# The wide cross attention as one pipeline of sixteen steps over four samples

## The chip, the cores and the metric

One core of a Trainium2 chip runs the whole network in one launch. The metric is device time in microseconds (us). TensorE is called PE, VectorE DVE, ScalarE ACT, GpSimd POOL and SyncE, which issues the transfers here, SP.

## The reference, cut to what matters

The network has four layers on x of shape (4 samples, 512 tokens, 128). The change concerns the second attention of layer 1, from 512 queries to 77 context rows of 64 values, with 16 heads of 32 ("wide"), and the feed-forward part behind it:

```python
xn, yn = _ln(x, lnx_g, lnx_b), _ln(y, lny_g, lny_b)
q = jnp.einsum('bsc,hcd->bhsd', xn, wq)
k = jnp.einsum('btc,hcd->bhtd', yn, wk)
v = jnp.einsum('btc,hcd->bhtd', yn, wv)
a = jax.nn.softmax(jnp.einsum('bhsd,bhtd->bhst', q, k) * D ** (-0.5), axis=-1)
o = jnp.einsum('bhst,bhtd->bhsd', a, v)
...
x_out = x + o @ li1_w + li1_b
h = jax.nn.gelu(_ln(x_out, ln3_g, ln3_b) @ li2_w + li2_b, approximate=False)
return x_out + h @ li3_w + li3_b
```

## The kernel before, in words

Each engine's program is written out by hand in the order in which it runs, block after block, with semaphores between engines and a barrier at the end of a block. A `Ring` is a few PSUM banks used in turn: PE waits in `fill` until the bank's last reader has freed it. Every query and key is kept as a high and a low part (`product`, lines 334 to 338: three products of 128x512), so that float32 precision comes out of three fast products.

The wide attention runs as two blocks, `block_wide_half(core, 0)` and `(core, 1)` (lines 2622 to 2717), each for two samples. A half has three stretches:

- the lead-in: keys (L778) and values (L2642) from the context, layer norm and turning of x (L297, L315, L321, L327), query projections (L336 to L338). The parts of keys and queries are written to DRAM (L827, L832) and read back in another layout, four heads side by side (L848, L867), by SP;
- eight steps, one per sample and group of four heads. For step n the first pass of scores (L926, 16 products of 78 columns) gives the maxima (L937, L947, L948); PE turns these (L957), ACT copies the turned row (L966), DVE copies it three times more (L973), and the second pass (L986) with the negated maximum as an extra row goes through the exponential on ACT (L996). Sums and values (both L1021) follow a step later, then the inverse of the sums on ACT (L1060 to L1063), a Newton step on POOL (L1071 to L1075) and the division on DVE (L1083). Step i looks two steps ahead with its first pass and one ahead with the turned maxima;
- the tail (`Tail`, lines 1842 to 1950): the product with li1 (L1864), layer norm, turning, li2 (three products for each of four tiles), gelu on ACT (L1914), li3 (L1902), and the last sum (L2705). Only the first sample's L1864 stands inside the steps.

`sm` and `rs`, the sums and their inverse, have one buffer each: `scalar_inverse` waits until the step before has been divided:

```python
        if k:
            a.wait_ge(self.b.O.free, k)
        a.activation(self.t.sm[:, :], bank, ACT.Copy)
```

In the trace the second half's tiles begin with w1b, the first's with w1a. The self attention before it (`block_self`, tiles s_) is one pipeline over four samples already, with its tails inside.

Of the kernel before, what the change touches and what calls it, by code (L numbers as in the profile page):

```python
# [16 lines left out]
P = 128  # L17
B, T, D = 4, 512, 128
NT = T // P
PAIR = 4  # L20
# [29 lines left out]
A_AT, E_AT = SPLIT["a1q"][0], SPLIT["eg"][0]  # L50
# [67 lines left out]
class Core:  # L118


    def __init__(self, nc, io, ctx):
# [29 lines left out]
        self.kw = nc.dram_tensor("k_scratch_wide", (PAIR, 2, DH, H, NKE), F32).ap()  # L151
        self.mem_a = ctx.enter_context(ExitStack())
        self.wa = [self.sb(self.mem_a)("w_attn_" + k, [P, E_AT - A_AT], F32R) for k in ("lo", "hi")]
# [14 lines left out]
    def W(self, name, hi, a=0, b=None):  # L168
        s, w = SPLIT[name]
        parts, at = (self.wsmall, A_AT - s if name == "M" else 0) if s < A_AT or name == "M" else \  # L170
            (self.wa, -A_AT) if s < E_AT else (self.we, -E_AT)
        s += at
        return parts[hi][:, s + a:s + (w if b is None else b)]
# [488 lines left out]
class Attention:  # L662

    def __init__(self, b, name, kind, t, scale, wq, bq, wk, bk):
        self.b, self.core, self.name, self.kind, self.t, self.scale = b, b.core, name, kind, t, scale
        self.wq, self.bq, self.wk, self.bk = wq, bq, wk, bk  # L680
        self.own = kind == "self"
        self.narrow = kind == "narrow"
        self.wide = kind == "wide"
        self.nkt = NT if self.own else 1
        self.keys = P if self.own else NK
        self.slots = 3 if self.own else 8 if self.narrow else 4
        self.steps = [(u, m) for u in range(HALF) for m in range(4)]
        self.units = len(self.steps) * self.nkt
        self.tiles = 1 if self.narrow else 4
        self.out_unit = 4 * self.nkt + (3 if self.own else 2)  # L690

        self.items = [(u, kind, m) for u in range(HALF) for m in range(self.tiles) for kind in (0, 1)]
        if not self.own:
            self.items.sort(key=lambda item: -item[1])
        self.s_hi = b.sem("a_hi")
        self.s_out = [b.sem(f"a_out{i}") for i in range(4)]
        self.s_kout = b.sem("a_kout")
        self.s_q = [b.sem(f"a_q{i}") for i in range(self.slots)]
        self.s_k = [b.sem(f"a_k{u}") for u in range(HALF)]
        self.s_kb = b.sem("a_kb")  # L700
        self.s_nm = b.sem("a_nm")
        self.s_mr = b.sem("a_mr")
        self.s_pm = b.sem("a_pm")
        self.s_pv = b.sem("a_pv")
        self.s_rs = b.sem("a_rs")
        self.s_nw = b.sem("a_nw")

    def last_of_unit(self, i):

        n, kt = divmod(i, self.nkt)  # L710
        return kt == self.nkt - 1 and (not self.narrow or self.steps[n][1] == 3)

    def sums(self, n):
        u, m = self.steps[n]
        return (self.name, "sum", u) if self.narrow else (self.name, "sum", u, m)

    def wait_pv(self, eng, i):

        if self.last_of_unit(i):
            self.b.O.read(eng, self.sums(i // self.nkt))  # L720
        else:
            eng.wait_ge(self.s_pv, sum(not self.last_of_unit(j) for j in range(i + 1)))

    def head(self, m, lane):
        return 4 * lane + m if self.narrow else 4 * m + lane

    def n_keys(self, kind):
        return T if (self.own or not kind) else NKE

    def q(self, n):  # L730

        slot = n % self.slots
        if self.narrow:
            return self.t.qs[:, slot // 4, slot % 4, :].unsqueeze(1)
# [2931 lines left out]
```

## Time and profile before

| what | value |
|---|---|
| median of 3 runs | 1487.2 us (1487.03 to 1489.21) |
| the profiled execution: its own time | 1487.99 us |
| its span, first to last instruction | 1486.1 us |
| mean granted TensorE clock | 0.845 |
| PE, DVE, ACT, POOL busy | 79%, 64%, 44%, 23% |

Read it so: the span is 1.9 us shorter than the execution's own time, and the execution lies 0.8 us above the median. The two wide halves run from 800.7 to 1096.2 us of the span. Busy shares are averages over all blocks and say little about one of them; what counts is the stretch.

### The profile page before, as it was taken

How to read it: one execution, taken by the hardware profiler on the slowest of the kernel's cores; microseconds unless marked ns; L12 is line 12 of the kernel's file. 1: busy time of each engine (PE TensorE's matmuls, PEld its weight loads, DVE VectorE, ACT ScalarE, POOL GpSimd, SP SyncE). 2: the span in 40 equal slices, each digit the busy share in tenths (PEclk: the TensorE clock that was granted, in tenths of full speed). 3: DMA queues.
4: the chain of work that ended last, by engine and by line, in shares of the span. 5: the costliest groups of instructions: out<-in, count | busy, mean ns of one | idle time of the engine just before them, and what ended most of it. 6: DMA issues, size and time to landing. Idle time of an engine off the chain costs nothing. (4 is left out here: it accounts for less than half of the span.)

```text
span 1486.1 us, 19361 instructions
## 1 busy us (share of the span) xinstructions
PE 1178.0 (79%) x6812; PEld 759.1 (51%) x6812; DVE 946.7 (64%) x2349; ACT 651.6 (44%) x1062; POOL 340.7 (23%) x293
## 2 busy tenths in 40 slices
PE   5687899975988988989874695569559997696885
PEld 4343787863444544444443553455346775474434
DVE  2763788996778668656633663466456656666745
ACT  2364645551566555555642253335332312332661
POOL 1320300000235334333441133113320001003112
PEclk8599899996899998999996567766789997696995
DMA  5210200007344433435000830083010000001101
GB/s 177 62 42 7 82 1 1 1 1 196 101 115 112 114 86 95 106 85 128 1 1 13 228 86 1 13 229 86 1 48 1 1 1 1 13 1 43 35 22 29
DMA packets 55502, 87.83 MB, mean 59 GB/s; under 512 B 14135, under 2 KB 19199, under 8 KB 55023
## 3 DMA queue, kind: packets, MB, share of 16 engines
q1 hardware_dynamic: 55407, 86.60, 21.7%
q8 instruction: 55, 0.90, 0.3%
q14 instruction: 40, 0.33, 0.1%
HBM read 51.84 MB, written 27.49 MB: 53 GB/s over the span
## 5 line engine op out<-in xcount | busy, mean ns | idle before, releaser
L2470 DVE TENSOR_REDUCE s_score_max<-banks 128x1 f32<-128x512 f32 x256 | 166.7, 685 | 85.1 <-PE banks L2129 84.6
L2325 ACT ACTIVATE s_weights<-banks 128x512 f32<-128x512 f32 x256 | 141.3, 595 | 130.7 <-PE banks L2147 130.1
L2129 PE MATMUL banks<-s_k_stack,s_q_stack 96*128 96x512 f32 x256 | 117.8, 471 | 38.2 <-DVE s_score_max L2470 21.3
L2426 POOL TENSOR_TENSOR s_masked<-s_weights,consts 128x512 f32<-128x512 f32 x64 | 82.1, 1283 | 233.5 <-ACT s_weights L2325 233.4
L2147 PE MATMUL banks<-s_q_stack,s_k_stack 104*128 104x512 f32 x256 | 117.6, 465 | 9.1 <-ACT s_weights L2325 4.2
L385 POOL TENSOR_TENSOR rstd<-var_eps,consts 128x4 f32<-128x4 f32 x28 | 29.4, 1050 | 305.3 <-DVE var_eps L379 304.8
L2147 PEld LDWEIGHTS banks<-s_q_stack,s_k_stack 104*128 104x128 f32 x256 | 50.4, 199 | 83.2 <-ACT s_weights L2325 55.7
L2129 PEld LDWEIGHTS banks<-s_k_stack,s_q_stack 96*128 96x128 f32 x256 | 54.2, 213 | 67.8 <-DVE s_score_max L2470 40.2
L1658 ACT ACTIVATE e_gate_silu<-e_gate_clipped 128x512 f32<-128x512 f32 x64 | 40.4, 631 | 70.3 <-DVE e_gate_clipped L1724 70.3
L1579 PEld LDWEIGHTS banks<-e_w,e_hidden 128*128 128x128 f32 x512 | 66.3, 192 | 7.9 <-issue 1.8
L2152 PE MATMUL banks<-s_weights,consts 128*32 128x512 f32 x512 | 69.9, 619 | 0.3 <-ACT s_inv_sums L2332 0.3
L1579 PE MATMUL banks<-e_w,e_hidden 128*128 128x128 f32 x512 | 68.6, 278 | 1.8 <-DVE e_hidden L1735 1.8
L1990 POOL TENSOR_TENSOR rstd<-var_eps,consts 128x4 f32<-128x4 f32 x16 | 16.2, 1014 | 205.3 <-DVE var_eps L1982 155.1
L1569 PE MATMUL banks<-normT_hi,e_w_hi 128*128 128x512 f32 x128 | 57.6, 450 | 3.8 <-ACT e_value L1660 2.2
L399 PE MATMUL banks<-consts,x_norm 128*128 128x128 f32 x112 | 25.5, 372 | 41.1 <-DVE x_norm L391 35.9
L1724 DVE TENSOR_SCALAR e_gate_clipped<-banks,cols 128x512 f32<-128x512 f32 x64 | 47.8, 747 | 14.8 <-PE banks L1571 14.7
L2860 ACT ACTIVATE e_gate_silu<-banks 128x512 f32<-128x512 f32 x36 | 21.6, 599 | 78.4 <-PE banks L338 78.4
L1571 PE MATMUL banks<-normT_hi,e_w_lo 128*128 128x512 f32 x128 | 52.3, 409 | 0.0
L1570 PE MATMUL banks<-normT_lo,e_w_hi 128*128 128x512 f32 x128 | 52.1, 407 | 0.0
L521 ACT ACTIVATE L0x_weights<-banks 77x512 f32<-77x512 f32 x64 | 35.1, 588 | 21.6 <-PE banks L513 21.2
L521 ACT ACTIVATE L3x_weights<-banks 77x512 f32<-77x512 f32 x64 | 35.0, 588 | 20.7 <-PE banks L513 20.4
L1735 DVE TENSOR_TENSOR e_hidden<-e_gate_silu,e_value 128x512 f32<-128x512 f32 x64 | 43.8, 685 | 0.1
(457 smaller groups left out, 3060.4 us busy)
## 6 DMA issues: line engine op xcount, KB each, us to landing
s_q_stack<-qk_scratch SPq DMA_DIRECT2D x48, 256.0 KB, 4.3
s_k_stack<-qk_scratch SPq DMA_DIRECT2D x48, 256.0 KB, 6.4
qk_scratch<-normT_hi SPq DMA_DIRECT2D x26, 256.0 KB, 2.0
qk_scratch<-normT_lo SPq DMA_DIRECT2D x26, 256.0 KB, 2.3
w1a_q_stack<-qk_scratch SPq DMA_DIRECT2D x24, 256.0 KB, 4.4
w1b_q_stack<-qk_scratch SPq DMA_DIRECT2D x24, 256.0 KB, 4.4
qk_scratch<-w1a_proj_parts SPq DMA_DIRECT2D x16, 256.0 KB, 6.2
qk_scratch<-w1b_proj_parts SPq DMA_DIRECT2D x16, 256.0 KB, 6.5
```

What stands on the lines that cost most here:

```text
L521: a.activation(self.t.p[0:self.keys, i % 3, lane, :], bank[0:self.keys, :], ACT.Exp, scale=self.scale)\
L1569: pe.matmul(bank, w1(wh, e, what, s), core.nh[:, u, :], start=True, stop=False)
L1570: pe.matmul(bank, w1(wh, e, what, s), core.nl[:, u, :], start=False, stop=False)
L1571: pe.matmul(bank, w1(wl, e, what, s), core.nh[:, u, :], start=False, stop=True).then_inc(ring.full, 1)
L1579: mm = pe.matmul(self_bank[0][:, i * P:i * P + P], hid[:, j % 3, i * P:i * P + P], w2[:, 2 * e + s, :], start=s == 0 and i == 0, stop=s == ...
L1724: v.tensor_scalar(gc[:, j % 4, :], bank, bias1(e, 0, s), 9.0, ALU.add, ALU.min).then_inc(b.D.free, 1)
L2129: pe.matmul(bank, qs[0:STK, n % 3, lane, t * P:t * P + P], ks[0:STK, n % 3, lane, :], start=True, stop=True)\
L2147: pe.matmul(bank, ks[0:STKM, n % 3, lane, kt * P:kt * P + P], qs[0:STKM, n % 3, lane, :], start=True, stop=True).then_inc(b.A.full, 1)
L2152: mm = pe.matmul(bank[32 * q:32 * q + 32, cols], stationary(q), moving(q), start=start, stop=stop, skip_group_check=True)
L2325: a.activation(weights(i)[:, lane, :], bank, ACT.Exp, scale=scale).then_inc(b.A.free, 1)
L2426: g.tensor_tensor(pm[:, i % 2, :, :], weights(i)[:, :, kt * P:(kt + 1) * P], core.K("mask").unsqueeze(1).to_broadcast([P, 4, P]), ALU.mult ...
L2470: v.tensor_reduce(mx[:, n % 2, t, lane:lane + 1], bank, AX, ALU.max).then_inc(b.D.free, 1)
```

## The change

The two halves become one block over four samples, with 16 steps.

- Keys of all four samples come from four products of 312 columns (before, 16 of 78) and go to DRAM in two transfers for each part, the first sample's and the other three's; they are read back in two groups.
- Queries 0 to 3 are projected in the lead-in, queries 4 to 15 each inside a step, four steps ahead. Turning of samples 2 and 3, all of the tails of samples 0 and 1 and the L1864 of sample 2 stand inside the steps; the rest of sample 2's tail and all of sample 3's follow the last step.
- ACT writes the turned maximum for four heads with one instruction (8x2048), and DVE's three copies are gone.
- `sm` and `rs` have two buffers, so the inverse waits for the division of two steps before.
- The turned maxima share the ring of the second pass (A), the query projections from 4 on share one bank with the turning and li3 (R). Gelu runs between exponentials, with a table load before it and one behind.

The core of the diff (`three` is the former `product`):

```diff
+                if n >= 2:
+                    b.O.done(a, ("o", n - 2))
+                a.activation(sm[:, n % 2, :], bank, ACT.Copy)
...
+            for i in range(STEPS):
+                todo = pieces(i + 2)
+                after = tails(i, 4)
+                if after:
+                    for piece in todo[:2]:
+                        scores(piece)
+                    sums(i - 1)
+                    values(i - 1)
+                for lane in range(4):
+                    exps(i, lane)
+                    if todo and not (after and lane < 2):
+                        scores(todo[lane])
+                    if lane == 1:
+                        if i + 1 < STEPS:
+                            turn_max(i + 1)
+                        if i and not after:
+                            sums(i - 1)
+                        if i + 4 < STEPS:
+                            project(i + 4)
+                        for u in tails(i, 2):
+                            out(u)
+                        for u in tails(i, 3):
+                            turn_out(u)
+                if i and not after:
+                    values(i - 1)
+                for u in turned(i):
+                    turn(u)
+                if i + 1 < STEPS:
+                    for u in tails(i, 3):
+                        widen(u, range(4))
+                for u in after:
+                    narrow(u)
+            sums(STEPS - 1)
+            values(STEPS - 1)
+            widen(PAIR - 2, range(4))
+            narrow(PAIR - 2)
+            out(PAIR - 1)
+            turn_out(PAIR - 1)
+            widen(PAIR - 1, range(4))
+            narrow(PAIR - 1)
...
+            def max_row(n):
+                bank = b.A.read(a, ("nm", n)).bitcast(BF16)
+                a.activation(qs[STK:STKM, n % 4, :, :], bank[STK:STKM, 0:T].unsqueeze(1).to_broadcast([8, 4, T]), ACT.Copy)\
+                    .then_inc(b.A.free, 1)
...
+            def write(n):
+                u, m = divmod(n, 4)
+                proj_ring(n).done(sp, ("q", n))
+                for part in range(2):
+                    sp.dma_start(core.qkd[u, 0, m, part], stage[:, n % 2, part, :]).then_inc(s_out[n % 2], 16)
+            def read(n):
+                u, m = divmod(n, 4)
+                written(sp, n)
+                if n >= 4:
+                    b.A.read(sp, ("st", n - 4, 3))
+                for g, part in enumerate((0, 0, 1)):
+                    sp.dma_start(f32(qs[32 * g:32 * g + 32, n % 4, :, :]),
+                                 core.qkd[u, 0, m, part].rearrange("(q d) n -> d q n", q=4)).then_inc(s_q[n % 4], 16)
```

`tails(i, k)` is the sample u with i = 4(u + 1) + k: out(0) stands in step 6, turn_out(0) and widen(0) in step 7, narrow(0) in step 8, those of sample 1 four steps later, out(2) in step 14 and turn_out(2) in step 15.

The order shows it at three places. ACT in a step of the first half before (w1a_weights are the exponentials):

```order
L996 ACTIVATE w1a_weights<-banks 77x512 x2
L966 ACTIVATE w1a_q_stack<-banks 8x512
L996 ACTIVATE w1a_weights<-banks 77x512 x2
L1060 ACTIVATE w1a_sums<-banks 128x512
L1061 ACTIVATE w1a_inv_sums<-banks 128x512
L1063 ACTIVATE w1a_inv_sums<-w1a_inv_sums 128x512
```

and now in step 7, the one with the first gelu:

```order
L2233 ACTIVATE w_weights<-banks 77x512 x2
L2224 ACTIVATE w_q_stack<-banks 8x2048
L2219 ACTIVATE w_q_parts<-banks,proj_bias 128x512
L2246 ACTIVATE normT_hi<-banks 128x512
L2233 ACTIVATE w_weights<-banks 77x512 x2
L2239 ACTIVATE w_sums<-banks 128x512
L2240 ACTIVATE w_inv_sums<-banks 128x512
L2242 ACTIVATE w_inv_sums<-w_inv_sums 128x512
L2256 ACT_TABLE_LOAD
L2256 ACTIVATE w_hidden<-banks,proj_bias 128x512 x4
L2287 ACT_TABLE_LOAD
```

The row copy has grown to 2048 columns, a projection's copy stands in every step up to the twelfth, and the gelus with two table loads stand between two steps' exponentials.

PE in a step of the first half before:

```order
L986 MATMUL banks<-w1a_q_stack,w1a_k_stack 77x512
L926 MATMUL banks<-w1a_k_stack,w1a_q_stack 128x78 x4
L957 MATMUL banks<-ident_bf,w1a_neg_max 8x128 x4
L1021 MATMUL banks<-w1a_weights,consts 32x512 x4
L986 MATMUL banks<-w1a_q_stack,w1a_k_stack 77x512
```

and now, in step 6:

```order
L2068 MATMUL banks<-w_k_stack,w_q_stack 128x78 x4
L2076 MATMUL banks<-ident_bf,w_neg_max 8x128 x4
L2092 MATMUL banks<-w_weights,consts 32x512 x4
L2049 MATMUL banks<-normT_hi,w_wide_hi 128x512
L2050 MATMUL banks<-normT_lo,w_wide_hi 128x512
L2051 MATMUL banks<-normT_hi,w_wide_lo 128x512
L2114 MATMUL banks<-w_f,w_heads_out 128x128 x16
L2087 MATMUL banks<-w_q_stack,w_k_stack 77x512
```

The three products of a projection (L2049 to L2051) and, in this step, the 16 of li1 (L2114) have come between the sums and the third lane of the second pass.

SP's queue for the first half before:

```order
L827 DMA k_scratch_wide<-w1a_proj_parts 4x128x78 x4
L848 DMA w1a_k_stack<-k_scratch_wide 32x1248 x3
L832 DMA qk_scratch<-w1a_proj_parts 128x512 x4
L867 DMA w1a_q_stack<-qk_scratch 32x4x512 x3
```

and now:

```order
L2487 DMA k_scratch_wide<-w_heads_out 128x312
L2487 DMA k_scratch_wide<-w_hidden 128x312
L2487 DMA k_scratch_wide<-w_heads_out 128x936
L2487 DMA k_scratch_wide<-w_hidden 128x936
L2493 DMA w_k_stack<-k_scratch_wide 32x4x312 x3
L2500 DMA qk_scratch<-w_q_parts 128x512 x4
L2508 DMA w_q_stack<-qk_scratch 32x4x512 x3
```

The keys leave as rows of 312 and 936 values instead of pieces of 78, and the queue goes on with two writes and three reads for each of the queries 4 to 15.

## Rows read from the trace of the kernel before

**Rows 1.** Stretches: start:end, length, busy of PE, PEld, DVE, ACT, POOL, clock, DMA.

```profile
800.70:848.20 47.50, 26.57 (x88) 19.57 (x89) 26.69 (x58) 12.89 (x22) 10.49 (x5) 0.57 0.60 157
848.20:905.50 57.30, 53.06 (x293) 31.38 (x293) 31.95 (x66) 30.68 (x55) 17.56 (x17) 0.71 0.30 82
905.50:948.20 42.70, 24.58 (x154) 18.28 (x152) 17.68 (x39) 12.27 (x19) 11.61 (x10) 0.83 0.00 0
950.00:995.30 45.30, 23.82 (x88) 17.31 (x88) 26.00 (x58) 12.65 (x22) 10.50 (x5) 0.62 0.59 147
995.30:1052.50 57.20, 52.91 (x293) 31.12 (x293) 32.20 (x67) 30.68 (x55) 17.60 (x17) 0.71 0.35 96
1052.50:1095.10 42.60, 24.37 (x154) 18.18 (x152) 17.68 (x39) 12.27 (x19) 11.59 (x10) 0.83 0.00 0
```

**Rows 2.** Timeline, first half's steps: four turnings of maxima on PE, one step apart in pairs.

```profile
862.40 0.22 PE L957 MATMUL banks<-ident_bf,w1a_neg_max 128*8 128x128 bf16 x1
...
867.90 0.39 PE L957 MATMUL banks<-ident_bf,w1a_neg_max 128*8 128x128 bf16 x4
...
878.02 0.27 PE L957 MATMUL banks<-ident_bf,w1a_neg_max 128*8 128x128 bf16 x1
...
887.20 0.27 PE L957 MATMUL banks<-ident_bf,w1a_neg_max 128*8 128x128 bf16 x1
```

**Rows 3.** Stretches again: ten microseconds of the steps, and the self attention.

```profile
870.00:880.00 10.00, 10.00 (x48) 5.31 (x40) 5.97 (x12) 5.84 (x11) 5.20 (x6) 0.50 0.33 80
...
420.00:780.00 360.00, 311.47 (x2107) 165.29 (x2106) 238.88 (x449) 202.58 (x327) 142.24 (x121) 0.93 0.32 85
```

**Rows 4.** Timeline of the first half's lead-in: keys, queries, first scores.

```profile
811.83 0.98 ACT L806 ACTIVATE w1a_proj_parts<-banks,proj_bias 128x78 fp32r<-128x78 f32 x4 [8.73 <-DMA k_scratch_wide<-w1a_proj_parts]
...
825.25 1.80 SPq L832 DMA_DIRECT2D qk_scratch<-w1a_proj_parts  x4
...
828.05 1.29 SPq L867 DMA_DIRECT2D w1a_q_stack<-qk_scratch  x3
...
833.51 2.75 PE L926 MATMUL banks<-w1a_k_stack,w1a_q_stack 96*128 96x78 f32 x12 [5.20 <-issue]
```

**Rows 5.** Timeline: PE's li1, and neighbouring projection triples' first products, at both clocks.

```profile
818.31 0.63 PE L336 MATMUL banks<-normT_hi,w_attn_hi 128*128 128x512 f32 x1
...
819.59 0.63 PE L336 MATMUL banks<-normT_hi,w_attn_hi 128*128 128x512 f32 x1
...
896.78 3.84 PE L1864 MATMUL banks<-w_f,w1a_heads_out 128*128 128x128 f32 x32
...
923.66 5.47 PE L1864 MATMUL banks<-w_f,w1a_heads_out 128*128 128x128 f32 x32 [4.03 <-DVE w1a_heads_out L1083]
...
938.64 0.48 PE L336 MATMUL banks<-normT_hi,w_attn_hi 128*128 128x512 f32 x1
...
939.43 0.39 PE L336 MATMUL banks<-normT_hi,w_attn_hi 128*128 128x512 f32 x1
```

**Rows 6.** ACT's timeline in the self attention: row copy, table load, gelu.

```profile
528.74 1.87 ACT L2316 ACTIVATE s_q_stack<-banks 8x2048 fp32r<-8x2048 bf16 x1
530.63 1.28 ACT L2344 ACT_TABLE_LOAD   x1
531.93 1.27 ACT L2344 ACTIVATE s_weights<-banks,proj_bias 128x512 f32<-128x512 f32 x2
```

**Rows 7.** Groups by line, wide halves: busy, mean ns of one, idle before them, releaser.

```profile
L1060 ACT ACTIVATE w1a_sums<-banks 128x512 f32<-128x512 f32 x8 | 4.8, 595 | 23.7 <-DVE w1a_heads_out L1083 23.7
...
L973 DVE CAST w1a_q_stack<-w1a_q_stack 8x512 fp32r<-8x512 f32 x24 | 15.4, 692 | 10.5 <-ACT w1a_q_stack L966 10.5
```

**Rows 8.** The page's DMA issues: count, KB each, median us to landing.

```profile
qk_scratch<-normT_hi SPq DMA_DIRECT2D x26, 256.0 KB, 2.0
...
w1a_q_stack<-qk_scratch SPq DMA_DIRECT2D x24, 256.0 KB, 4.4
...
qk_scratch<-w1a_proj_parts SPq DMA_DIRECT2D x16, 256.0 KB, 6.2
```

More of the change, by code:

```diff
@@ L2619, in _ @@
                 read(n)
[L2622 to L2634 removed]
+    core.mem_a.close()
@@ L2638, in _, with turned, tails @@
+        def turned(i):
+            return [u for u in range(2, PAIR) if i == 4 * u - 7]
+        def tails(i, k):
+            return [u for u in range(PAIR - 1) if i == 4 * (u + 1) + k]
         @b.block.tensor
         def _(pe):
[L2640 to L2646 removed]
@@ new lines, in lanes, with sums @@
+            def lanes(bank, stationary, i):
+                for q in range(4):
+                    mm = pe.matmul(bank[32 * q:32 * q + 32, :], stationary(q), p[:, i % 3, q, :], start=True, stop=True,
+                                   skip_group_check=True)
+                return mm
+            def sums(i):
+                bank = b.S.fill(pe, ("sum", i))
+                b.A.done(pe, ("st", i, 3))
+                if i == 0:
+                    pe.wait_ge(s_zero, 2)
+                lanes(bank, lambda q: core.K("ones"), i).then_inc(b.S.full, 1)
@@ new lines, in narrow @@
+            def narrow(u):
+                bank = b.R.fill(pe, ("li3", u))
+                b.A.done(pe, ("li2", u, 3))
+                for i in range(NT):
+                    tok = slice(i * P, i * P + P)
+                    for m in range(4):
+                        mm = pe.matmul(bank[:, tok], hid[:, m, tok], core.F("a2li3", m * P, m * P + P), start=m == 0, stop=m == 3)
+                mm.then_inc(b.R.full, 1)
+            for m in range(4):
+                keys(m)
+            turn(0)
@@ new lines, in rest @@
+            def rest(u):
+                g.wait_ge(s_xb, 2 * u + 2)
+                b.D.done(g, ("li1", u))
+                g.tensor_tensor(x1(u), x1(u), x_out(u), ALU.add).then_inc(s_xr, 1)
+            g.memset(vv[:, :, :], 0.0).then_inc(s_zero, 1)
+            norm.gpsimd(g, 0)
+            norm.gpsimd(g, 1)
+            g.wait_ge(s_n, 2)
+            for k in range(12):
+                ins = g.memset(p[:, k // 4, k % 4, :], 0.0)
+            ins.then_inc(s_zero, 1)
+            biases(0)
@@ L2682, in _ @@
+            for i in range(STEPS):
+                for u in starts(i):
+                    norm.gpsimd(g, u)
+                for u in tails(i, 2):
+                    tail.gpsimd(g, u)
+                    rest(u)
+                if i:
+                    newton(g, i - 1)
+                if i % 4 == 3 and i + 1 < STEPS:
+                    biases(i // 4 + 1)
+            tail.gpsimd(g, PAIR - 1)
+            rest(PAIR - 1)
         @b.block.vector
@@ L2720, in block_experts1 @@
+            for us in (first, others):
+                for part in range(2):
+                    write_keys(part, us)
+            read_keys(first)
+            write(0)
+            write(1)
+            read(0)
+            write(2)
+            read(1)
+            write(3)
+            read(2)
+            read_keys(others)
+            read(3)
+            for n in range(4, STEPS):
+                write(n)
+                read(n)
+    core.mem_b.close()
 def block_experts1(core):
```

991 lines of the change are left out of this document (373 added, 618 removed).

## The prediction

> **What bounds the kernel now.** I read the stretches first, cut where the block's character changes: in each half a lead-in up to the first product of the second pass, the steps up to the last one, and the tail [rows 1]. With 1.8 us between the halves and 1.1 us behind the second they make 47.5 + 57.3 + 42.7 + 1.8 + 45.3 + 57.2 + 42.6 + 1.1 = 295.5 us. The reader is to see how uneven they are: PE is busy for 53 of 57 us in the steps, but for 26.6 of 47.5 in a lead-in and 24.6 of 42.7 in a tail. Lead-ins and tails are chains of short work, each handed from one engine to the next, and they take 178 of the 295 us.
>
> Then the steps' own clock and period. In both halves the granted clock averages 0.71 [rows 1]; that is a mixture of the two levels, 1.2 and 2.4 GHz, the upper one for (0.71 - 0.5) / 0.5 = 0.42 of the time. From one turned maximum to the next a step takes 867.90 - 862.40 = 5.50 us at the upper level and 887.20 - 878.02 = 9.18 us at the lower [rows 2]. At the lower level PE is the bound: it is busy for all of 870 to 880 and still at 0.50 [rows 3]. At the upper one the chain through the other engines shows: ACT sat idle for 23.7 us in a half before it copied sums, because the division before had not freed their only buffer [rows 7].
>
> Last, the lead-in. The second pair of key transfers holds ACT for 8.73 us; the first query write leaves at 825.25, its read at 828.05, and the first scores run at 833.51, with some 15 us more until the steps begin [rows 1, 4].
>
> **What the change removes and adds.** *One lead-in in place of two.* Keys of all samples go out together and nothing waits to reuse their buffers. ACT had copied the first sample's keys at 811.83 - 8.73 = 803.1, 2.4 us into the half [rows 4]; four times the columns, with the layer norm of the first sample between them on DVE, I put at 6 us. I allow the transfers 5 us (two transfers took 8.7 with small pieces [rows 4]), two query writes as before 828.05 - 825.25 = 2.8 us, the three reads to the first scores 833.51 - 828.05 = 5.5 us [rows 4], and 2 us for issuing the key reads between. The first scores then begin 21 us in. Two sets of scores and one turning, 2 x 4.8 + 2 us at the lower clock (the row shows twelve of sixteen products in 2.75 us after a start at that clock [rows 4], and other engines' readers set the pace), add 12: 33 us. Bounds: 30, if keys land at once, and 37, if query reads queue behind the other samples' keys; the old 47.5 had two waits for keys in it. Removed: 47.5 + 45.3 - 33.
>
> *One tail in place of two.* The last tail keeps its chain, but the second-last sample's li2 and li3 now fill the wait in which the last step is divided. I take 39, between 36 (the wait filled) and the old 42.7 [rows 1]. The barrier between the halves, 1.8, goes.
>
> *Sixteen steps.* A projection is three products: triples start 819.59 - 818.31 = 1.28 us apart at the lower clock and 939.43 - 938.64 = 0.79 at the upper [rows 5]. So a step with one costs PE 5.50 + 0.79 = 6.3 or 9.18 + 1.28 = 10.5 us. ACT's share: one row copy of 1.87 us for four heads [rows 6], and eight operations on 512 columns (four exponentials, the projection, three for the inverse) at 0.595 [rows 7], 6.6 us. At the upper level ACT is thus the bound, 16 x 6.6 = 106 us; at the lower one PE is, 16 x 9.18 + 12 x 1.28 = 162. DVE loses the copies, 24 of 692 ns in each half [rows 7], on the path from maxima to second pass; the longer row copy takes their place there, so I count no gain. The second buffer of sums takes ACT's wait away; that is in the upper value, which has ACT working without a pause.
>
> *Tails and turns inside the steps.* PE gets three li1 (3.84 or 5.47 us each [rows 5]), two li3 of the same shape, five sets of four transposes (a quarter of that by count) and two li2 of four triples. At the upper clock that is 11.5 + 7.7 + 4.8 + 6.3 = 30 us, at the lower 16.4 + 10.9 + 6.8 + 10.2 = 44. As PE and ACT are both close to full in a step, I lay all of it on the path. Four table loads in the stream make 4 x 1.28 = 5.1 us [rows 6].
>
> So the steps make 136 us at the upper level throughout, 206 at the lower. With the mixture of the old steps, 0.42 and 0.58 of the time: 1 / (0.42/136 + 0.58/206) = 170, and 5 for the table loads: 175. I keep that mixture because the exponentials, scores and sums that make most of a step are unchanged.
>
> **The sum.** 33 + 175 + 39 + 1 = 248 us in place of 295.5, so 47.5 us less. Against the profiled execution's 1488.0 that is 1440.5; the median of the runs is 0.8 lower: **1440 us**. The other blocks keep their instructions; weights that lie in another place cost nothing in the profile.
>
> **A rule against it.** In the self attention, where gelu already stands between exponentials, the row copy ends at 530.61, the load starts at 530.63 and gelu at 531.93: a switch costs its 1.28 us and no more [rows 6]. The Trainium skill, in "ScalarE: Activation LUTs", What ACT_TABLE_LOAD costs, puts a switch at about 2.66 us, as a drain goes with the load, and advises to do all of one table set before the next. By that the four switches would cost 10.6 us instead of 5.1, and the time would be 1446; the trace does not show the drain.
>
> **Rivals.** *The clock stays up.* PE's long waits are in lead-ins and tails, and the new steps are denser with 512-column products. The self attention, built as one pipeline, holds 0.93 [rows 3], the upper level for 0.86 of the time. Then the steps take 1 / (0.86/136 + 0.14/206) + 5 = 148 us and the kernel 1413. Against it: the first pass, 16 short products with a weight load each, is still a third of a step (16 at the rate of the row's twelve are 3.7 of 10.5 us [rows 4]), and busy stretches stay at 0.50 [rows 3]. The Trainium skill, "TensorE: Matmul & The Clock Gate", Part 1, says that the throttled state is the default and activity releases it, which speaks for this case.
>
> *The clock stays down* and PE paces every step: 206 + 5 = 211, hence 1476. For it: a busy PE at 0.50 for ten microseconds on end [rows 3]. Against: the steps around 862 and the tail at 938 ran at the upper level [rows 2, 5].
>
> *The query transfers become the pace, and it is slower.* Before, only four projections of a half were behind the first scores and their transfers were issued early. Now each query is projected in the middle of step i and its scores are due at the start of step i + 2. At the lower clock its projection is done 4.6 + 1.3 us into the step, ACT and DVE need 1.3; then the write takes 2.8 to 6.7 us (its landing in the busy lead-in was 6.2 [rows 8]) and the read 5.5: 15.5 to 19.4 us for two steps, so 7.8 to 9.7 a step, just under PE's 10.5. It decides when a step passes (295.5 - 33 - 39 - 1 - 44 - 5) / 16 = 10.8 us, that is when write and read together take 14.4 us instead of 8.3 to 12.2. At 17 us a step is 12.1, the steps 194 + 49, and the kernel 1508. For it: a few queries in flight at once took the writes' landing from 2.0 to 6.2 us [rows 8]. Against: a step of 1.3 MB needs little of the engines, which were at 0.30 [rows 1], and at 0.32 in the self attention [rows 3] the same writes land in 2.0 us, reads of the wide queries overall in 4.4 [rows 8].
>
> **How the numbers follow.** Forecast, a mixture near the old one, 1440 with 1425 to 1458 around it: 0.55. Clock up, 1413: 0.22. Clock down, 1476: 0.14. Transfers, 1508: 0.05. The rest, 0.04, is the clock down with the worst ends of lead-in and tail (37 and 42.7), 1484, which is within 0.2% (3 us, about what can be told from no change) of the old time. Faster 0.91, same 0.04, slower 0.05. The range of 8 in 10 leaves out the lower part of the second case, the upper part of the third, and the fourth: 1410 to 1470.
>
> **What would show it.** One block of about 248 us; first scores about 21 us after its start and the second pass at 33; steps together about 175 us at a clock near 0.71; ACT busy for more than 6 us in each step, with its wait for the divided heads gone; a last tail of 39 us. It is wrong if scores wait for query reads in most steps, if PE waits for gelu or the row copy in each step, or if the clock of the steps is above 0.85 or at 0.5.

## The result, and the profile after

The changed kernel takes **1421.08 us** in the median of four runs (1413.94 to 1425.26), the kernel before 1488.14 beside it: ratio 0.9539, 95% interval 0.9511 to 0.9567. That is 67 us less, where 47.5 were forecast; the range held it. The profiled execution took 1425.26 us, its span is 1423.6.

The stretches of the changed kernel, cut as in [rows 1] (start:end, length, busy time of PE, PEld, DVE, ACT, POOL, clock, DMA share, GB/s): lead-in to the first product of the second pass, sixteen steps, tail.

```profile
804.50:835.80 31.30, 24.94 (x72) 14.37 (x72) 17.74 (x49) 13.92 (x16) 11.95 (x17) 0.61 0.79 220
835.80:995.30 159.50, 136.01 (x821) 91.94 (x821) 75.59 (x188) 104.27 (x147) 61.47 (x56) 0.82 0.41 110
995.30:1031.90 36.60, 24.75 (x151) 17.69 (x149) 12.04 (x26) 12.14 (x19) 5.42 (x5) 0.88 0.00 1
```

With 1.5 us behind them they make 228.9 us in place of 295.5. Against the forecast: lead-in 31.3 (33), steps 159.5 (175), tail 36.6 (39), end 1.5 (1). So 66.6 us left the block; the span lost 62.5, as the block begins 3.8 us later than in the profile of before (in the profiles below its first product starts anywhere from 798 to 809 us, so this is no effect of the change). The reader is to see that the steps carry 15.5 of the 19 us of surprise, and that their clock is 0.82, not 0.71.

The lead-in, as the timeline has it on SP and PE (compare [rows 4]):

```profile
813.17 1.96 SPq L2493 DMA_DIRECT2D w_k_stack<-k_scratch_wide  x3
816.14 2.10 SPq L2500 DMA_DIRECT2D qk_scratch<-w_q_parts  x4
819.36 1.30 SPq L2508 DMA_DIRECT2D w_q_stack<-qk_scratch  x3
...
825.38 1.99 PE L2039 MATMUL banks<-w_ctx,ctxT_norm 64*77 64x512 f32 x2 [0.21 <-DVE w_v_wide L2352]
827.30 3.63 PE L2068 MATMUL banks<-w_k_stack,w_q_stack 96*128 96x78 f32 x16
...
835.88 0.69 PE L2087 MATMUL banks<-w_q_stack,w_k_stack 104*77 104x512 f32 x1
```

The first scores run 22.8 us into the block (forecast 21) and follow the projected values without a wait: PE's own work ends last there, not a transfer. The margin is some 2 us: in the run `both` below, where the values stand behind the first scores, these run 20.6 us into the block and do wait for their query's read:

```profile
819.86 3.78 PE L2068 MATMUL banks<-w_k_stack,w_q_stack 96*128 96x78 f32 x16 [1.08 <-DMA w_q_stack<-qk_scratch]
```

Steps at the upper level: each line is the first second-pass product of a step (compare [rows 2]).

```profile
853.24 0.48 PE L2087 MATMUL banks<-w_q_stack,w_k_stack 104*77 104x512 f32 x1
...
859.29 0.46 PE L2087 MATMUL banks<-w_q_stack,w_k_stack 104*77 104x512 f32 x1
...
866.02 0.46 PE L2087 MATMUL banks<-w_q_stack,w_k_stack 104*77 104x512 f32 x1
...
872.86 0.46 PE L2087 MATMUL banks<-w_q_stack,w_k_stack 104*77 104x512 f32 x1
```

They last 6.05, 6.73 and 6.84 us (forecast 6.6). The busy times in these three steps, in the order of the stretches above:

```profile
853.24:859.29 6.05, 5.79 (x46) 3.63 (x44) 2.85 (x7) 5.93 (x9) 3.17 (x3) 1.00 0.76 201
859.29:866.02 6.73, 5.99 (x48) 3.58 (x44) 3.54 (x9) 6.21 (x10) 3.18 (x3) 1.00 0.76 193
866.02:872.86 6.84, 5.97 (x48) 3.58 (x44) 3.42 (x9) 6.18 (x10) 5.24 (x5) 1.00 0.47 143
```

PE and ACT are both nearly full. In the second and the third PE stood still for 0.74 and 0.87 us, for a query's read, which with its 5.99 and 5.97 us of work makes their length; ACT's 6.2 us lie close behind. ACT's groups by line in all sixteen steps (busy, mean ns | idle before them; compare [rows 7]):

```profile
L2233 ACT ACTIVATE w_weights<-banks 77x512 f32<-77x512 f32 x62 | 34.7, 587 | 30.7 <-PE banks L2087 30.3
L2224 ACT ACTIVATE w_q_stack<-banks 8x2048 fp32r<-8x2048 bf16 x15 | 28.1, 1871 | 3.0 <-PE banks L2076 1.9
...
L2239 ACT ACTIVATE w_sums<-banks 128x512 f32<-128x512 f32 x14 | 8.2, 588 | 0.0
```

The wait before the copied sums, 23.7 us in each old half (13.2 of them inside its steps), is gone, and ACT waits 30.3 us for PE's second pass instead. Only 0.9 us of these lie in the three steps above; the rest lies where PE ran at the lower level, stood still or worked on a tail. What PE waits for in the steps (us in all, times, longest):

```profile
PE banks L2121 <- DVE w_q_parts L2369: 7.9, 2, 4.0
...
PE banks L2068 <- DMA w_q_stack<-qk_scratch: 5.4, 4, 2.7
...
PE banks L2121 <- DVE x_norm L1332: 3.5, 1, 3.5
```

L2121 is the turning of a normalized tail; L2068 are first scores, which wait for their query's read. Reads and writes land in 4.3 and 2.4 us, near the 4.4 and 2.0 of [rows 8].

**Where the clock falls.** Read in half microseconds, the steps' clock falls six times: at 878.0, 905.0, 922.5, 949.5, 970.0 and 994.0, and rises again at 891.5, 912.0, 925.5, 963.5, 973.5 and 997.5. Two falls and a rise, in stretches of one microsecond (busy time of PE first, clock third from the end):

```profile
872.00:873.00 1.00, 1.00 (x9) 0.16 (x4) 1.00 (x3) 1.00 (x4) 0.96 (x1) 1.00 1.04 274
874.00:875.00 1.00, 0.00 (x0) 0.00 (x0) 0.99 (x5) 0.63 (x2) 0.00 (x0) 1.00 1.06 244
876.00:877.00 1.00, 1.00 (x9) 0.95 (x9) 0.25 (x1) 0.08 (x1) 1.00 (x2) 1.00 0.19 70
878.00:879.00 1.00, 1.00 (x6) 0.28 (x2) 1.00 (x4) 1.00 (x1) 0.87 (x2) 0.50 0.69 184
888.00:889.00 1.00, 1.00 (x12) 0.57 (x13) 0.80 (x2) 0.37 (x2) 0.00 (x0) 0.50 0.97 223
...
892.00:893.00 1.00, 1.00 (x11) 1.00 (x10) 0.31 (x1) 0.58 (x1) 0.00 (x0) 1.00 0.00 0
...
948.00:949.00 1.00, 0.00 (x0) 0.00 (x0) 1.00 (x3) 0.00 (x0) 0.89 (x2) 1.00 0.00 0
950.00:951.00 1.00, 0.12 (x1) 0.15 (x2) 0.73 (x2) 0.00 (x0) 0.43 (x1) 0.50 0.00 0
```

PE stands still at 874 (2.66 us, up to 875.98, for a query's read) and at 948 (4.05 us, the turning): 0.50 comes 2 us behind the first pause and within the second, and stays when PE is full again. The other four falls stand so too, behind or in pauses of 3.87 us (905), 0.46 and 0.74 us (922), 1.12 us (970) and 3.46 us (994). The steps of the kernel before had PE waiting only here:

```profile
PE banks L1021 <- ACT w1a_inv_sums L1061: 3.9, 3, 2.1
```

Those are the sums, held up by the inverse, which waited for the division because there was one buffer; in the first half's steps the clock falls at 869.0 and 903.0, at the end of the first and the third of these pauses, and behind the first it stayed at 0.50 for 20.5 us. The second brought no fall:

```profile
869.21 1.94 PE L1021 MATMUL banks<-w1a_weights,consts 128*32 128x512 f32 x8 [0.92 <-ACT w1a_inv_sums L1061]
...
893.76 1.06 PE L1021 MATMUL banks<-w1a_weights,consts 128*32 128x512 f32 x8 [0.89 <-ACT w1a_inv_sums L1061]
...
903.17 1.93 PE L1021 MATMUL banks<-w1a_weights,consts 128*32 128x512 f32 x8 [2.10 <-ACT w1a_inv_sums L1061]
```

In these two profiles and in those of all the runs below, each of the 70 falls within steps comes in a pause of PE or at most 2.1 us behind one, but not each pause brings a fall. In the changed kernel 0.74 us at 860 and 0.87 at 867 passed at 1.00, and in `no_tails` 1.76 us at 891:

```profile
891.00:892.00 1.00, 0.00 (x0) 0.00 (x0) 0.25 (x1) 0.66 (x2) 0.75 (x1) 1.00 1.01 324
```

### The profile page after: what moved, and what is told of

It reads as the page before. It is cut to its first block and busy times, and to the rows that moved or that the text cites. A ratio compares the mean times of both kernels' runs of the same rounds, so it can differ in the third digit from the quotient of the medians.

```text
span 1423.6 us, 19208 instructions
## 1 busy us (share of the span) xinstructions
PE 1159.5 (81%) x6788; PEld 750.8 (53%) x6788; DVE 898.0 (63%) x2286; ACT 669.8 (47%) x1052; POOL 339.8 (24%) x309
## 5 line engine op out<-in xcount | busy, mean ns | idle before, releaser
L387 POOL TENSOR_TENSOR rstd<-var_eps,consts 128x4 f32<-128x4 f32 x28 | 29.4, 1050 | 305.2 <-DVE var_eps L381 304.6
L1327 POOL TENSOR_TENSOR rstd<-var_eps,consts 128x4 f32<-128x4 f32 x24 | 24.3, 1013 | 273.2 <-DVE var_eps L1319 155.1
L2375 DVE TENSOR_REDUCE w_score_max<-banks 128x4 f32<-128x308 f32 x64 | 29.3, 473 | 41.6 <-PE banks L2068 41.5
L2068 PEld LDWEIGHTS banks<-w_k_stack,w_q_stack 96*128 96x128 f32 x256 | 47.1, 242 | 13.4 <-DMA w_q_stack<-qk_scratch 6.8
L2233 ACT ACTIVATE w_weights<-banks 77x512 f32<-77x512 f32 x64 | 35.7, 587 | 30.7 <-PE banks L2087 30.3
```

Of the source, the lines that this page charges most:

```text
L2068: mm = pe.matmul(bank[:, KSLOT * q:KSLOT * q + NKE], qs[0:STK, n % 4, q, t * P:t * P + P], ks[0:STK, q, u, m, :], start=True, stop=True)
```

## The experiments

Two theories stood against each other. **P** (pauses): the clock falls behind pauses of PE, so what takes pauses away gives time twice. **M** (mixture), my forecast's: the kind of products sets the level; later **L**, that the level rises in runs of long products. A row gives the profiled execution's steps beside the median of all runs.

| run | median us (runs) | ratio to the kernel before, 95% | steps us, clock |
|---|---|---|---|
| after_again | 1418.51 (6) | 0.9536, 0.9509 to 0.9563 | 154.5, 0.84 |
| one_buffer | 1441.96 (6) | 0.9697, 0.9670 to 0.9724 | 173.4, 0.80 |
| old_two_buffers | 1456.96 (4) | 0.9777, 0.9750 to 0.9804 | 43.8 and 46.7, 0.88 and 0.85 |
| one_product | 1424.82 (4) | 0.9552, 0.9526 to 0.9578 | 162.7, 0.75 |
| no_tails | 1386.66 (4) | 0.9304, 0.9287 to 0.9322 | 125.8, 0.83 |
| narrow_row | 1427.57 (4) | 0.9602, 0.9555 to 0.9650 | 166.3, 0.82 |
| small_keys | 1444.13 (4) | 0.9678, 0.9639 to 0.9716 | 156.1, 0.85 |
| no_loads | 1423.99 (4) | 0.9543, 0.9507 to 0.9579 | 154.6, 0.84 |
| query_first | 1428.31 (5) | 0.9600, 0.9576 to 0.9625 | 159.1, 0.86 |
| turn_later | 1412.50 (5) | 0.9504, 0.9479 to 0.9529 | 139.7, 0.91 |
| both | 1406.27 (6) | 0.9432, 0.9416 to 0.9447 | 155.9, 0.77 |
| both_ahead | 1408.65 (5) | 0.9448, 0.9428 to 0.9469 | 142.4, 0.88 |

The runs came in three sets, beside which the kernel before took 1488.05 us (after_again, one_buffer, query_first, turn_later), 1489.57 (no_tails, one_product, both, both_ahead) and 1489.98 (the other four). Differences below are of medians; those from after_again to a run of another set can be out by some 2 us for that alone.

**The changed kernel again.**

> The changed kernel once more, for the differences of the other runs on the same chip. Both theories: 1414 to 1425 us, steps of about 160 us at a clock near 0.82. Theory P (pauses): each fall of the clock in the steps comes within some microseconds of a pause of PE of a microsecond or more, as in the first trace (pauses at 873, 901, 918 to 922, 947, 968 and 990 us, falls at 878, 905, 922, 949, 970 and 994). Theory M (mixture): the level depends on what kind of products make up the steps, not on single pauses; then falls without a pause ahead of them turn up.

The time came as expected, with steps of 154.5 us at 0.84, and its four falls again stand in or behind pauses. Ten runs of it, of both sets, span 1413.84 to 1425.26 us, 0.8%; so differences of a few us between two versions are read from medians and intervals, not from one profile each.

**One buffer in place of two.**

```diff
-                if n >= 2:
-                    b.O.done(a, ("o", n - 2))
-                a.activation(sm[:, n % 2, :], bank, ACT.Copy)
+                if n >= 1:
+                    b.O.done(a, ("o", n - 1))
+                a.activation(sm[:, 0, :], bank, ACT.Copy)
```

> One buffer of sums and inverses in place of two: the inverse waits for the division of the step before again. Theory P: PE's sums wait for the inverse as before the change (pauses of about 2 us, three in the first eight steps of the kernel before), each brings a stretch at 0.50, and the steps' clock goes back from 0.82 to 0.70 to 0.76: steps of 168 to 178 us in place of 160, the kernel 1429 to 1440. Theory M: the same products at the same clock, 0.82; ACT has 55 us of idle time in the steps to wait in, so the kernel stays at 1420 to 1424. Third, my prediction's own reading (ACT is the bound at the upper level, and waits for the divided heads 23.7 us in eight steps): about 47 us of waits in sixteen steps, of which up to half show, 1445.

1441.96 us, 23.5 more. The waits in its steps, ACT's and then PE's:

```profile
ACT w_sums L2239 <- DVE w_heads_out L2396: 24.5, 13, 3.0
...
PE banks L2076 <- ACT w_weights L2233: 18.3, 10, 3.0
```

The wait goes through to PE: while ACT waits for the division it takes no exponentials, their banks stay full, and PE can't turn the next maxima. The steps of after_again and then of this run:

```profile
832.20:986.70 154.50, 131.59 (x821) 87.90 (x821) 75.73 (x188) 104.39 (x148) 61.49 (x56) 0.84 0.42 112
836.20:1009.60 173.40, 141.23 (x820) 92.87 (x821) 75.67 (x188) 105.46 (x148) 60.71 (x56) 0.80 0.37 100
```

They are 18.9 us longer: PE stands still for 9.3 us more (32.2 in place of 22.9) and is busy for 9.6 us more with the same products, at the lower clock. So the wait and the level have about equal parts in the steps. The tail, where ACT waits for the last divisions too, is some 6 us longer. M's 1420 to 1424 did not come. 1441.96 lies between P's 1440 and the third reading's 1445, and neither is right as it stands: P had the steps (168 to 178) but too low a clock (0.70 to 0.76), the third had 47 us of waits, where ACT waited for 24.5.

**The buffer alone, in the old kernel.**

```diff
-        if k:
-            a.wait_ge(self.b.O.free, k)
-        a.activation(self.t.sm[:, :], bank, ACT.Copy)
+        if k >= 2:
+            a.wait_ge(self.b.O.free, k - 1)
+        a.activation(self.t.sm[:, k % 2, :], bank, ACT.Copy)
```

> The kernel before with this one part of the change: two buffers for the sums and their inverses. In the changed kernel one buffer cost 23 us. If the wait stood on the path in the old steps as it does in the new: 24.5 us of ACT waiting in the new, 23.7 us in each old half, 20 to 35 us less than before, 1453 to 1468, and the three pauses of PE before its sums (2.1 us each in a half) are gone. If the old steps were bound by PE at the lower level (busy for 53 of 57 us): 6 to 10 us less, 1478 to 1482. If the clock gains from the pauses that go: steps' clock from 0.71 to 0.8 or more, another 8 us less.

1456.96 us: 33 less than the 1489.98 of the kernel before in that set, about half of the whole change. (Its profiled execution, 1461.43, is the slowest of the four.) Its steps:

```profile
852.30:896.10 43.80, 42.45 (x294) 26.28 (x293) 32.47 (x68) 30.43 (x55) 19.21 (x18) 0.88 0.44 118
982.40:1029.10 46.70, 43.73 (x293) 26.30 (x293) 32.22 (x68) 30.43 (x55) 19.10 (x18) 0.85 0.45 116
```

They are the products of [rows 1] in the same order and number, in 43.8 and 46.7 us in place of 57.3 and 57.2, and PE's busy time falls from 53 to 42.5 and 43.7 us. PE had hardly waited before (4 us), so most of what it gained is the level: in the first half the clock rises at 862.8 and never falls again within the steps, in the second it falls once, at 1019.9, behind a pause of 1.57 us. M is refuted: the same products ran at another level. P is borne out in this: with the pauses before the sums the falls behind them went.

**One product per query in place of three.**

```diff
-                three(bank, "a2q", (m * P, m * P + P), nl(u), nh(u)).then_inc(proj_ring(n).full, 1)
+                if n < 4:
+                    mm = three(bank, "a2q", (m * P, m * P + P), nl(u), nh(u))
+                else:
+                    mm = pe.matmul(bank, core.W("a2q", 1, m * P, m * P + P), nh(u), start=True, stop=True)
+                mm.then_inc(proj_ring(n).full, 1)
```

> Queries 4 to 15 come from one product instead of three (the two with the low parts are left out, so those queries are less exact); everything else stays. Sum: 24 products of 0.39 at the upper level or 0.63 at the lower, 9 to 15 us less PE work in the steps. Theory L: the run of eight sums and three projection products, in which the level rose at 850 and 891 us, is two shorter; low stretches last longer and the clock goes below 0.80: 0 to 5 us less, 1414 to 1419. Theory P: the clock stays at 0.82 to 0.84, 1404 to 1409. Third (at the upper level ACT or the query transfers pace the step, not PE): little to gain in steps at the upper level, 1410 to 1415.

24 long products fewer, and the time is 1424.82, no less than with them. Its steps in two stretches:

```profile
836.80:889.00 52.20, 51.00 (x217) 31.53 (x217) 24.06 (x68) 33.77 (x46) 16.47 (x16) 0.50 0.60 155
889.00:999.50 110.50, 90.14 (x581) 61.99 (x581) 51.77 (x121) 71.46 (x103) 44.96 (x41) 0.87 0.31 84
```

PE is busy for 51 of 52.2 us and the clock stays at 0.50 to 889, 52 us into the steps; with three products it rises 12 to 15 us into them, in the first profile and in after_again. So a full PE alone did not raise it here. Of the rises in the changed kernel's steps four stand in or right behind long products (the eight sums and three projections at 850 and 891, li2 at 912 and 963), but those at 925 and 973 stand in li3, whose products are of 128x128 and not of 128x512. And in the profile of `both`, with all three products, the first rise comes only 26 us into the steps. So this run, of which there is one profile, speaks for L, and other rows speak against it: what raises the level stays open.

**The tails of two samples left out.**

```diff
-            return [u for u in range(PAIR - 1) if i == 4 * (u + 1) + k]
+            return [u for u in range(PAIR - 2, PAIR - 1) if i == 4 * (u + 1) + k]
...
```

> The tails of samples 0 and 1 are left out altogether (their li1, layer norm, turning, li2, gelu, li3 and both table switches; those two samples' output lacks them); sample 2's and 3's stay where they are, at the steps 14 and 15 and behind the last. PE was busy for some 33 us with them in the steps. By my sum (all of it on the path, the clock a constant 0.82) the steps lose 33 us of work, 8 us of pauses at the turning and 5 us of table loads, 1373 to 1378. Theory L (the level rises in runs of long products, and the tails bring such runs): without them a low stretch lasts 10 to 20 us as in the kernel before, the steps' clock goes back to 0.71 to 0.78, and only 15 to 25 us are gained, 1394 to 1403. Theory P (pauses alone decide, and the turning's pauses are gone): clock 0.9 or more, 50 us gained or more, 1368 or less.

1386.66 us, 32 less: between my sum and L. The steps are 125.8 us at 0.83. Neither extreme came: two of the three pauses at the turning went, but query reads held PE for 11.3 us in nine places, probably since shorter steps leave the transfers less time, and three of the four falls came behind those. The in-step tails cost about what PE was busy with them in the first profile (33 us).

**The row copied by two engines.**

```diff
-                a.activation(qs[STK:STKM, n % 4, :, :], bank[STK:STKM, 0:T].unsqueeze(1).to_broadcast([8, 4, T]), ACT.Copy)\
-                    .then_inc(b.A.free, 1)
+                a.activation(qs[STK:STKM, n % 4, 0, :], bank[STK:STKM, 0:T], ACT.Copy).then_inc(b.A.free, 1)
...
+                for q in range(1, 4):
+                    ins = v.tensor_copy(rows[:, q, :], f32(rows[:, 0, :]))
...
```

> The turned maximum is copied by ACT for one head and by DVE for the other three, as before. ACT saves 16 x 1.28 = 20 us, DVE gets 48 copies of 0.69, 33 us. If ACT is the bound of a step at the upper level, as in my sum (6.6 us of ACT work a step), steps get up to 1 us shorter: 1405 to 1412. If PE and the chain through the maxima set the step, DVE's three copies stand ahead of the query's low part and of the maxima, so the second pass and the query writes come 1 to 2 us later: pauses of PE in some steps, 1424 to 1435. My prediction counted the exchange at nothing: 1414 to 1423.

1427.57 us, 9 more. The stretch of its steps:

```profile
831.00:997.30 166.30, 135.81 (x820) 90.25 (x821) 98.89 (x233) 85.80 (x148) 61.86 (x56) 0.82 0.38 104
```

ACT's busy time is 18.5 us below the 104.3 of the changed kernel and the steps are longer: ACT's load as a whole was not their bound. What DVE does later because of the copies makes PE wait 10.8 us (7.9 before) for w_q_parts ahead of the turning, and 10.3 us in three places where it had not waited for DVE in the first profile (4.6 for normT_lo, 3.9 for w_score_max, 1.8 for x_inner). Whether ACT binds the plain steps at the upper level is not decided by this run, as it loads DVE instead.

**Keys in small pieces.**

```diff
-                sp.dma_start(core.kw[part, :, :, us].rearrange("q d u m n -> (q d) (u m n)"),
-                             parts[part][:, us, :, :].rearrange("p u m n -> p (u m n)")).then_inc(s_kout[us.start], 16)
+                for u in range(us.start, us.stop):
+                    sp.dma_start(core.kw[part, u].rearrange("d m q n -> q d m n"), parts[part][:, u, :, :])\
+                        .then_inc(s_kout[us.start], 16)
...
```

(The scratch in DRAM and the reads follow the same layout.)

> Keys go out and come back as before the change: each sample in transfers of its own, written in pieces of 78 columns, eight writes and twelve reads in place of four and six. By my lead-in's working, in which the key transfers stand on the path to the first scores (5 us with large pieces, 8.7 with small ones), the lead-in loses 3.7 us or more: 1422 or more. By the trace of the changed kernel the first scores follow the projected values on PE without a wait, and the first keys, read at 813.2, have 14 us until 827.3: no change, 1414 to 1423. Third: the other samples' keys, smaller pieces in more transfers, delay the query reads of the first steps by 2 to 4 us and bring a pause: 1422 to 1426.

1444.13 us, 26 more (21 by the ratios): the largest miss among the expectations. Its lead-in takes 52.4 us in place of 31.9, its steps are as before. The lead-in, on SP and on PE:

```profile
814.51 9.58 SPq L2488 DMA_DIRECT2D k_scratch_wide<-w_heads_out  x3
824.13 9.09 SPq L2488 DMA_DIRECT2D k_scratch_wide<-w_hidden  x3
...
837.16 1.97 SPq L2501 DMA_DIRECT2D qk_scratch<-w_q_parts  x4
...
845.14 1.12 PE L2045 MATMUL banks<-consts,x_norm 128*128 128x128 f32 x4 [23.31 <-DVE x_norm L1332]
```

SP spends 3.1 us on issuing each of these six writes in pieces of 78 columns, where a large one takes 0.43. They stand in its queue ahead of the first query's write, which leaves at 837, 31 us into the block, instead of 816, 12 us into it; ACT can't write the third query before the first has left, DVE waits for ACT, and normalizes the second sample only then. It is issuing, not moving, that costs: from 814.5 to 833.3 the DMA engines are busy for 0.31 of the time and move 54 GB/s, a fifth of what they reach right behind (265 from 838 to 850). The Trainium skill, "Perfetto Trace Analysis", What "DMA-bound" means, says that the issuing engine's slices are the making of descriptors and not data movement; SP's 9.58 us for three transfers agree.

**Without gelu and its table loads.** (The hidden values pass with their bias alone.)

```diff
-                    a.activation(hid[:, m, :], bank, ACT.Gelu, bias=core.bias[:, 16 + m:17 + m]).then_inc(b.A.free, 1)
+                    a.activation(hid[:, m, :], bank, ACT.Identity, bias=core.bias[:, 16 + m:17 + m]).then_inc(b.A.free, 1)
...
-                        a.preload_act_table_set("natural_log_exp_and_others")
```

> Gelu is left out of the wide tails (hidden values pass with their bias alone), and with it the five table loads of the block, four of them in the steps; all else stays. By my sum (each load 1.28 us on the path): 5 to 6.4 us less, 1412 to 1414. By 2.66 us a switch, as the Trainium skill (ScalarE: Activation LUTs, What ACT_TABLE_LOAD costs) has it: 11 to 13 us less, 1405 to 1408. If ACT's idle time in the steps hides the four: 1 to 2 us less, 1416 to 1418.

1423.99 us: no gain that shows. ACT's busy time in the steps is 5.3 us smaller (99.05 of 104.39), the steps are 154.6 us, as with the loads. So these seem to lie in ACT's waits for PE; the intervals would still hide a gain of a few us, but not one of 11. The rule of 2.66 us a switch, from the Trainium skill, "ScalarE: Activation LUTs", What ACT_TABLE_LOAD costs, is not seen on this path, and neither are the row's 1.28.

**The query first.**

```diff
+                        if i + 4 < STEPS:
+                            project(i + 4)
                         if i + 1 < STEPS:
                             turn_max(i + 1)
...
-                        if i + 4 < STEPS:
-                            project(i + 4)
```

(ACT's program likewise.)

> PE and ACT take the query projection of a step ahead of the turned maxima, so each query is written some 2 to 3 us earlier in its step. PE's four waits for query reads (5.4 us, the longest 2.7) should go. Theory P: with the wait of 2.66 us goes the fall from 878 to 891 us: 5 + 6 = 11 us less, 1409, clock 0.86. Theory M: 3 to 5 us less, 1416. Third (the turned row becomes the pace): the row copy starts 0.7 us later in each of twelve steps, and if the second pass waits for it, up to 8 us more, 1428.

1428.31 us, 10 more: the third theory. PE's waits for reads are gone, those at the turning (L2121) stay, and others came, for the row copy (L2087) and for the maxima (L2068):

```profile
PE banks L2121 <- DVE w_q_parts L2369: 8.3, 2, 4.2
PE banks L2087 <- ACT w_q_stack L2224: 6.8, 8, 1.6
PE banks L2068 <- DVE w_score_max L2375: 3.8, 1, 3.8
```

The profiled execution, 1421.18, is the fastest of the five.

**The turning later, DVE's tiles spread.**

```diff
-                        for u in tails(i, 3):
-                            turn_out(u)
+                for u in tails(i, 3):
+                    turn_out(u)
                 if i and not after:
                     values(i - 1)
...
```

> The turning of the normalized tail goes from the middle of its step to behind the last of the four second-pass products, and DVE's four normalized tiles are spread between its other work. The three pauses of PE before that turning (3.9, 4.05 and 3.5 us) should go. Theory P: with them go three falls that cost about 7, 14 and 3.5 us at the lower level, half of which is lost time: 11 + 8 to 12 = 19 to 23 us less, 1397 to 1403, steps' clock near 0.9. Theory M: only idle time goes, 6 to 11 us, 1409 to 1415, clock 0.82. Third (the wait only moves): PE waits for the turned tile before li2 instead, 0 to 4 us less.

1412.50 us, 6 less; the intervals of the ratios overlap, so this gain is not certain. Its profiled execution (1407.64 us, the fastest of the five) has the shortest steps of all that leave nothing out:

```profile
834.50:974.20 139.70, 124.23 (x816) 81.73 (x816) 71.89 (x185) 104.03 (x147) 57.55 (x53) 0.91 0.47 124
```

What is left of the waits at the turning:

```profile
PE banks L2121 <- DVE x_norm L2408: 2.1, 2, 1.0
```

The waits at the turning fell from 11.4 to 2.1 us and the clock rose to 0.91, which is P's picture, but the median gained what M's number was. Of the four falls that are left one stands behind a query's read (2.56 us), two at the waits for the turning that are left (1.0 us each), and one behind waits of 0.46 and 0.75 us.

**With both ends of the block reordered.**

```diff
...
             widen(PAIR - 2, range(4))
-            narrow(PAIR - 2)
             out(PAIR - 1)
+            narrow(PAIR - 2)
...
```

> The later turning with spread tiles (the run before), and two orders at the block's ends: in the lead-in the values of samples 2 and 3 are projected behind the first scores, in the last tail the li1 of sample 3 goes ahead of the li3 of sample 2, which then fills the wait for the layer norm. If the lead-in is a chain on PE (PE went from the values to the first scores without a pause, after 4 us of values), it loses 3 to 4 us, and the tail 3 to 3.7 (one li3): 1412.5 - 6 to 8 = 1405 to 1407. If the first scores wait for their query's read instead (issued at 819.4, landing 4.3 us later), the lead-in loses 0 to 1: 1408 to 1410.

1406.27 us, the fastest version here that leaves nothing out and below both kernels. The profile, of its slowest run (1418.52 us), does not show where the further 6 us lie: the lead-in is 31.9 us as in after_again, as the values, now behind the first scores, are still PE's work ahead of the second pass, and the tail is 36.6, as in the first profile. In its steps one pause of 1.2 us at 866 was followed by 27 us at 0.50.

**And each query a step earlier.**

```diff
-                        if i + 4 < STEPS:
-                            project(i + 4)
+                        if i + 5 < STEPS:
+                            project(i + 5)
```

> The same, and each query projected five steps ahead of its use in place of four (the fifth before the first step). PE waited 4 to 5 us for query reads and one stretch at 0.50 followed. If the write was what was late (the read left when the write had landed, 4.8 us behind it), the read now leaves at the end of the step four before, 1.5 to 2 us earlier: waits go, 1400 to 1404. If the read waits for its buffer, or reads and writes queue on each other, the waits stay and the fifth projection costs its 1 us in the lead-in: 1406 to 1408.

1408.65 us, the same as without. The reads' waits went from 2.5 to 0.9 us, and those for the maxima from 1.5 to 5.8 us.

## Why the forecast was right in sign and 19 us too cautious

- **Lead-in**, 33 against 31.3: the size was right, the path was not, so the size is partly luck. I had put keys' and queries' transfers on it; PE's products and the chain with ACT and DVE set it, and the transfers lie beside them, by the 2 us that `both` shows. small_keys shows why they can: the large pieces free SP's queue, worth some 21 us of lead-in, which I had priced as 3.7 us of landing.
- **Tail**, 39 against 36.6 and 1.5 behind it: near the lower bound, the filled wait.
- **Steps**, 175 against 159.5. The step that failed is "I keep that mixture because the exponentials, scores and sums that make most of a step are unchanged": the clock was 0.82, not 0.71. With the measured 0.82, a share of 0.64 at the upper level, my own sum gives 1 / (0.64/136 + 0.36/206) + 5 = 160. That closeness is partly luck: the loads' 5 us don't show on the path, at 0.91 the formula gives 150 where turn_later took 139.7, and its 5.47 us for li1 at the lower level [rows 5] were read from a run of products in which the clock rose midway (0.50 to 926, 0.84 from there to 929.5), so the 206 is somewhat too low. old_two_buffers shows that the old mixture was made by the wait for the single buffer, with products and order unchanged.
- **The second buffer**, "that is in the upper value, which has ACT working without a pause": I had read ACT's 23.7 us as a cost at one level only. It is worth 33 us in the old kernel and 23.5 in the new one, the largest of the parts that a run here takes away alone. The change without it, one_buffer, gives 46 us against the kernel before: the forecast's 47.5 is near that by chance, as its clock (0.71) was not that run's (0.80).
- **ACT as the bound at the upper level**: not shown. In the three plain steps at 853 to 873 ACT is busy for 18.3 of 19.6 us and PE for 17.75; the 6.6 us fitted, but in two of the three PE's work and its wait for a read make the length. Over all the steps ACT was not the bound: it waited 30.3 us for PE's second pass.
- **Tails in the steps**, all of it on the path: right for the two that no_tails leaves out, 32 us.
- **The row copy, counted at nothing**: about 9 us, by narrow_row.
- **Rivals.** "The clock stays up" (1413) came nearer than the forecast, for a reason that I had not given: not denser products but missing pauses. The query transfers did not become the pace, though PE waited for them four times and one fall, of 13.5 us, followed.

Still open: what ends a low stretch. They lasted from 3 to 52 us, with PE full for most of that; one_product and four of six rises in the changed kernel's steps point to runs of long products, two rises in li3, the late one in `both`, and no_tails, which did not show the loss that L then wants, do not. Open too is why one pause brings a fall and another of the same length does not.

## What to carry to other kernels

Before you carry an old clock over to a changed stretch, look what PE did ahead of each fall: here the waits ahead of falls lasted 0.7 to 5.5 us, and the clock stayed at the lower level for 3 to 27 us, so in the old kernel a second buffer that took away 8 us of PE's waits was worth 33. Look at the issuing queue's own rows for transfers in small pieces; what stands behind them is late by their issue time, not their landing. And a wait of an engine that isn't the bound can go through to the bound by the banks between them, as ACT's did in one_buffer.

## What was unexpected of the hardware

Four normalized tiles of 128x128 took DVE 1.11 us where POOL was idle and three times that where POOL worked throughout; the changed kernel's timeline has both:

```profile
900.31 3.46 DVE L1332 TENSOR_SCALAR x_norm<-w_x_out,mean_var,rstd 128x128 f32<-128x128 f32 x4 [0.49 <-POOL rstd L1327]
...
1036.21 1.11 DVE L393 TENSOR_SCALAR x_norm<-x_res,mean_var,rstd 128x128 f32<-128x128 f32 x4 [1.13 <-POOL rstd L387]
```

From 900.25 to 904.9 POOL ran operations on 128x512 with gaps of less than 0.1 us. These 3.46 us stand ahead of the query's low part on DVE and make most of the pause before the turning, at the end of which the clock fell. Second, in one_product a PE that was busy for 51 of 52.2 us stayed at 0.50 for all of them.
